# A planned attention and mixture-of-experts layer: new durations and due times, larger transfers through DRAM, one bank of value sums for two head groups

## What was changed

Three things change together.

1. **Transfers.** Each part of q and k is now stored as often as there are pieces that want it (`store_pieces`: six DMAs per store, of 64 partitions each, 64, 128 or 192 KB), so that the pieces lie in DRAM as they stand in QA and KA. A load is then two DMAs of 48 partitions, 384 KB each, where it was 12 of 8 partitions. The order of the pairs and of the columns of the q and k weights (and of `head_sel`) is changed to fit.
2. **One bank for two groups.** VA has the values of a head in columns 16 to 24 of its 32. Odd groups use these 32 columns, even groups the 32 that begin 16 later, so that an even group's sums fall in rows 0 to 8 of a head's 32 rows and an odd group's in rows 16 to 24. Both add up in the same bank. `oevac`, `oT` and `ocopy` run once for two groups: 16 times where it was 32, the copy with 288 columns instead of 144.
3. **The order.** Almost all durations in `work()`, the lags (LAG by the engine of what is waited for), and the tables OFF, STAY, PERIOD, UNIT_T and AHEAD have other values, and a table SHIFT moves the due time of single kinds. So the order of all engines' lists and the banks change.

The number and size of all matmuls but the transposes of OS stay as they are.

```diff
-PART_PAIRS = [(0, 0), (0, 1), (1, 0), (1, 1), (0, 2), (2, 0)]
+PART_PAIRS = [(0, 1), (0, 0), (0, 2), (1, 0), (1, 1), (2, 0)]
+Q_PIECES = [slice(0, 3), slice(3, 5), slice(5, 6)]
+K_PIECES = [slice(1, 6, 2), slice(0, 5, 4), slice(2, 3)]
...
+LAG = {"pe": 0.24, "dve": 0.16, "act": 0.17, "pool": 0.15, "sp": 0.15}
...
+ON = {"act": ("evac", "expa", "oevac", "et", "aTe", "xhe", "sco", "relu", "sq", "cTe", "devac", "whigh"),
+      "pe": ("fill", "max", "mT", "exp", "pv", "oT", "aT", "proj", "xT", "logits", "up", "dn", "cT", "yT"),
+      "pool": ("rstd1", "split", "tailw", "ao", "rstd2", "parts"),
+      "sp": ("xload", "kst", "kld", "qst", "qld", "xres", "rows", "cst", "bc", "yst")}
...
-        W[name] = (eng, us, [x if len(x) == 2 and isinstance(x[0], tuple) else (x, 0.15) for x in behind if x])
+        W[name] = (eng, us, [x if len(x) == 2 and isinstance(x[0], tuple) else (x, LAG[kind_engine(x[0])]) for x in behind if x])
...
-            put(("stats1", b, h), "dve", 1.15, (("xload", b), 4.4))
-        put(("aggr1", b), "dve", 1.4, ("stats1", b, 1))
+            put(("stats1", b, h), "dve", 0.8, (("xload", b), 3.5))
+        put(("aggr1", b), "dve", 0.85, ("stats1", b, 1))
...
-            put(("evac", b, c), "act", dict(l=0.3, s=0.62).get(c, 1.05), (("fill", b, c), 0.2))
+            put(("evac", b, c), "act", dict(l=0.2, s=0.55).get(c, 0.91), (("fill", b, c), 0.24))
...
-        put(("kst", b), "sp", 1.85, ("ksplit", b, 1), later(old("kld", b - 1, PIECES - 1), 2.0))
-        for j in range(PIECES):
-            put(("kld", b, j), "sp", 0.6, (("kst", b), 1.8), old2("expa", b - 2, 1, NG - 1, len(EXP_UNITS[1]) - 1))
...
+        put(("kst", b), "sp", 3.9, ("ksplit", b, 1), later(old("kld", b - 1), 4.5))
+        put(("kld", b), "sp", 0.7, (("kst", b), 1.9), old2("expa", b - 2, 1, NG - 1, len(EXP_UNITS[1]) - 1))
...
+            put(("qst", b, w), "sp", 3.9, ("qsplit", b, w, 1), later(old("qld", b - 1, w), 4.5))
+            put(("qld", b, w), "sp", 0.7, (("qst", b, w), 1.9), old("expa", b - 1, w, NG - 1, len(EXP_UNITS[w]) - 1))
...
-                    put(("expa", b, w, g, n), "act", 1.04, (("exp", b, w, g, n), 0.2))
+                    put(("expa", b, w, g, n), "act", 0.91, (("exp", b, w, g, n), 0.25))
...
-                    put(("pv", b, w, g, k), "pe", 0.12 + nt * 1.72e-3, ("expa", b, w, g, need - 1),
-                        *((turn("oevac", m - 1), ("evac", b, "s")) if k == 0 else ()))
...
+                    put(("pv", b, w, g, k), "pe", 0.03 + nt * 1.66e-3, ("expa", b, w, g, need - 1),
+                        *((turn("oevac", m2 - 1, NG // 2), ("evac", b, "s")) if k == 0 and g % 2 == 0 else ()))
+                if g % 2 == 0:
+                    continue
+                put(("oevac", b, w, half), "act", 0.48, (("pv", b, w, g, len(PV_STEPS[w]) - 1), 0.2), turn("oT", m2 - 1, NG // 2))
+                put(("oT", b, w, half), "pe", 0.44, ("oevac", b, w, half), old("ao", b - 1, w))
+                put(("ocopy", b, w, half), "dve", 0.4, (("oT", b, w, half), 0.24))
...
-            put(("relu", b, u), "act", 0.62, (("up", b, u), 0.2))
-            put(("sq", b, u), "act", 0.65, ("relu", b, u))
+            put(("up", b, u), "pe", 0.7, ("xle", b, w), ("wlow", 0), used, unit("dn", m - NHB))
+            put(("relu", b, u), "act", 0.48, ("up", b, u))
+            put(("sq", b, u), "act", 0.51, (("relu", b, u), 0.13))
...
-                put(("had", b, u), "dve", 0.72, ("sq", b, u), (("bc", b, routed_of(u)), 2.2))
...
+                put(("had", b, u), "dve", 0.58, (("sq", b, u), 0.24), (("bc", b, routed_of(u)), 2.4))
...
-SWITCH, STAY = 0.1, 20.0
-STARTUP, PERIOD = 40.0, 105.0
-OFF = {"att0": 0.0, "att1": 55.0, "ffn0": 79.0, "ffn1": 192.0, "prep": -38.0, "post": -16.0, "max": -37.0}
-UNIT_T = 4.0
-AHEAD = {"pe": 0.1, "dve": 0.0, "act": 0.1, "pool": 0.0, "sp": 0.0}
+SWITCH, STAY = 0.09, 4.9
+STARTUP, PERIOD = 40.0, 103.4
+OFF = {"att0": -46.6, "att1": 49.2, "ffn0": 109.3, "ffn1": 163.9, "prep": -51.0, "post": -32.9, "max": -44.2}
+UNIT_T = 3.8
+AHEAD = {"pe": 0, "act": 0.19, "dve": 0, "pool": 0.38, "sp": 0.29}
+SHIFT = {"mT": -13.9, "pv": 6.3, "dn": 25.0, "had": 4.6, "red": -9.3, "fill": -5.8, "mfin": 13.6, "rows": 3.0, "ocopy": -9.6, "exp": -5.6, "oT": -4.2}
...
+    return stage_due(name) + SHIFT.get(name[0], 0.0)
...
+        if kind in ("oevac", "oT", "ocopy"):
+            g = 2 * g + 1
...
-        VA = sb("VA", [P, NS // P, NH, 32])
+        VA = sb("VA", [P, NS // P * NH * 32 + 16])
+        VAH = VA[:, 0:NS // P * NH * 32].rearrange("p (c h x) -> p c h x", h=NH, x=32)
...
-        Qd = nc.dram_tensor("q_parts", [NW, 3, 2, HS, NPAIR, WIN], bf16, kind="Internal").ap()
+        Qd = nc.dram_tensor("q_parts", [NW, 2, PIECES, HS, NPAIR, WIN], bf16, kind="Internal").ap()
         Cd = nc.dram_tensor("combine", [NW, NE, WIN], f32, kind="Internal").ap()
-        Kd = nc.dram_tensor("k_parts", [3, 2, HS, NPAIR, NS], bf16, kind="Internal").ap()
+        Kd = nc.dram_tensor("k_parts", [2, PIECES, HS, NPAIR, NS], bf16, kind="Internal").ap()
...
+            def store_pieces(dst, parts, pieces, signal):
+
+                for a, js in enumerate(pieces):
+                    for e in range(2):
+                        to = dst[e, js].rearrange("j d q s -> (d q) j s")
+                        _, n, size = to.shape
+                        sp.dma_start(to, parts[HALF * e:HALF * e + HALF, a].unsqueeze(1).to_broadcast([HALF, n, size])).then_inc(signal, 16)
+
             def store_k(b):
                 sp.wait_ge(s_ksplit, b + 1)
                 if b:
-                    sp.wait_ge(s_ka, 16 * 2 * PIECES * b)
-                for a in range(3):
-                    sp.dma_start(Kd[a].rearrange("e d q s -> q (e d) s"), Kparts[:, a, :]).then_inc(s_kd, 16)
-
-            def load_k(b, j):
-                if j == 0:
-                    sp.wait_ge(s_kd, 48 * b + 48)
-                    if b >= 2:
-                        sp.wait_ge(s_expa, EXPN * (b - 1))
-                        sp.wait_ge(s_red, MAXN * (b - 1))
+                    sp.wait_ge(s_ka, 32 * b)
+                store_pieces(Kd, Kparts, K_PIECES, s_kd)
...
+            def load_k(b):
...
+                    r = HALF * e
+                    sp.dma_start(KA[r:r + ROW_CONST, b % 2, :, :], Kd[e].rearrange("j d q s -> (j d) q s")).then_inc(s_ka, 16)
...
-                    ins = act.activation(VA[:, :, :, 0:HS], full[:, 0:WIN].rearrange("p (c h d) -> p c h d", c=4, d=HS), ACT.Copy)
+                    ins = act.activation(VAH[:, :, :, 16:16 + HS], full[:, 0:WIN].rearrange("p (c h d) -> p c h d", c=4, d=HS), ACT.Copy)
...
-                m = (b * NW + w) * NG + g
-                if k == 0:
...
+                m = ((b * NW + w) * NG + g) // 2
+                if k == 0 and g % 2 == 0:
...
+                    v0 = 32 * (NH * c + G * g + h) + 16 * (1 - g % 2)
                     ins = pe.matmul(opsum[32 * h:32 * h + 32, t0 - WIN * w:t0 - WIN * w + nt],
-                                    VA[:, c, G * g + h, :], PT[:, pv_number(b, w, g, k) % NPT, h, 0:nt],
-                                    start=(c == 0), stop=(c == 2 * w + 1), skip_group_check=True)
+                                    VA[:, v0:v0 + 32], PT[:, pv_number(b, w, g, k) % NPT, h, 0:nt],
+                                    start=(c == 0 and g % 2 == 0), stop=(c == 2 * w + 1 and g % 2 == 1), skip_group_check=True)
...
-                    dve.tensor_copy(ATT[:, tiles(w), G * g:G * g + G, :],
-                                    single("oT", b, w, g).rearrange("p (i h d) -> p i h d", i=WT, h=G)[:, :, :, 0:HS + 1]).then_inc(s_ocopy, 1)
+                    dve.tensor_copy(ATT[:, tiles(w), 2 * G * g:2 * G * g + 2 * G, :].rearrange("p i (s h) d -> p i s h d", s=2),
+                                    single("oT", b, w, g).rearrange("p (i h s d) -> p i s h d", i=WT, h=G, s=2)[:, :, :, :, 0:HS + 1]
+                                    ).then_inc(s_ocopy, 1)
```

More of the change, by code:

```diff
@@ L156, in work @@
                 old("ksplit", b - 1, 1) if a == 0 else old("evac", b - 1, "s"))
-            put(("sums", b, a), "dve" if first else "pool", 2.3 if first else 2.9, ("tails", b, a))
+            put(("sums", b, a), "dve" if first else "pool", 2.0 if first else 3.0, ("tails", b, a))
         for k in range(2):
-            put(("ksplit", b, k), "dve", 1.15, ("sums", b, 0), later(old("kst", b - 1), 2.0), ("ksplit", b, 0) if k else None)
+            put(("ksplit", b, k), "dve", 1.1 if k else 1.65, ("sums", b, 0), later(old("kst", b - 1), 2.0), ("ksplit", b, 0) if k else None)
@@ L210, in work @@
             prev = None
             for kind, eng, us, *more in chain:
-                put((kind, b, w), eng, us, (prev, 0.2) if prev else None, *more)
+                put((kind, b, w), eng, us, prev, *more)
                 prev = (kind, b, w)
@@ L657, in _ @@
                 sp.wait_ge(s_out[w], 16 * B)
[L658 to L659 removed]
+                sp.wait_ge(s_qd[w], 96 * B)
+            sp.wait_ge(s_kd, 96 * B)
         @block.gpsimd
```

125 lines of the change are left out of this document (61 added, 64 removed).

## What the kernel has to compute

```python
x = x + attention(layernorm(x))
x = x + moe(layernorm(x))

# attention: 16 heads of 8 channels
q, k, v = split(x @ W_attn.T)
# sets: all aligned blocks of 4, 8, 16, ... 1024 tokens; K, V = sums of k, v over a set
logits = q . K * scale for sets that end at or before t, and q . (sum of k over t's own partial block of 4)
out = softmax(logits) @ V  (the partial block with its own value sum)
return out @ W_proj.T

# moe: 32 experts of 64, 6 chosen per token out of the 4 best of 8 groups, weights from sigmoids
h = relu(x @ up.T) ** 2 * combine
return h @ down + relu(x @ shared_up.T) ** 2 @ shared_down.T
```

## Where the time went without the edit

| | |
|---|---|
| median of 3 runs | 697.29 us |
| lowest and highest run | 695.19, 701.6 us |
| the profiled execution | 699.56 us, its span 697.6 us |
| instructions | 10796 |
| mean granted TensorE clock | 0.924 |
| DMA | 58.75 MB, mean 84 GB/s |

### One profiled run, no edit

How to read it: one execution, slowest core, us unless ns; L and a number is a source line. 1 busy time by engine, 2 the same in 40 slices (tenths; PEclk the granted TensorE clock), 3 DMA queues, 4 the chain that set the end, 5 groups by cost and what they waited for, 6 DMA issues and landing times.

```text
span 697.6 us, 10796 instructions
## 1 busy us (share of the span) xinstructions
PE 580.4 (83%) x3632; PEld 284.3 (41%) x3632; DVE 441.1 (63%) x1079; ACT 385.3 (55%) x559; POOL 122.2 (18%) x275
## 2 busy tenths in 40 slices
PE   2347888789988895899999884989998889899987
PEld 1143234344443333343555343334454343355543
DVE  2729886764798695557658782656757873335633
ACT  1211446657554472775665561666664468785665
POOL 2401225211201441111000720021010210100000
PEclk9855889979999996999999996899999999999999
DMA  7351000533512025143151243034243200244253
GB/s 167 86 175 47 4 3 2 158 97 97 118 46 66 17 89 106 47 80 105 61 167 62 80 105 71 10 76 115 66 137 105 67 17 9 81 158 125 74 179 94
DMA packets 44634, 58.75 MB, mean 84 GB/s; under 512 B 8388, under 2 KB 26084, under 8 KB 43300
## 3 DMA queue, kind: packets, MB, share of 16 engines
q1 hardware_dynamic: 44580, 58.07, 29.3%
HBM read 50.31 MB, written 7.34 MB: 83 GB/s over the span
## 4 chain that ended last, share of the span: by engine, by line
PE 56%; DVE 22%; ACT 7%; issue 7%; DMA 5%; SPq 3%; POOL 1%; DVEq 0%; ACTq 0%; POOLq 0%
PE sums_ps L1022 15%; PE ring L1010 11%; DVE MXR L1124 11%; PE sums_ps L954 9%; PE ring L961 3%; PE ring L938 3%; PE ring L876 3%; ACT PT L782 3%; DVE H L1223 3%; PE ring L933 2%; PE ring L916 2%; DMA QA<-q_parts 2%; PE ring L989 2%; DMA WB<-combine 1%; PE ring L910 1%
## 5 line engine op out<-in xcount | busy, mean ns | idle before, releaser
L782 ACT ACTIVATE PT<-ring 128x1024 f32<-128x1024 f32 x160 | 157.3, 1029 | 119.8 <-PE ring L938 119.0
L1124 DVE TENSOR_REDUCE MXR<-ring 128x4 f32<-128x1024 f32 (+2 forms) x192 | 175.1, 949 | 73.3 <-PE ring L916 72.6
L1022 PE MATMUL sums_ps<-H,wdown 128*128 128x512 f32 x288 | 148.8, 614 | 10.5 <-DVE H L1223 10.1
L1223 DVE TENSOR_TENSOR H<-RV,WB 128x512 f32<-128x512 f32 x128 | 89.4, 706 | 81.2 <-ACT RV L793 69.9
L840 ACT ACTIVATE RV<-ring 128x512 f32<-128x512 f32 x144 | 84.6, 594 | 72.3 <-PE ring L1010 69.9
L954 PE MATMUL sums_ps<-PT,VA 128*32 128x512 f32 (+1 forms) x768 | 92.9, 576 | 0.4 <-ACT PT L782 0.2
L1010 PE MATMUL ring<-XH,WUH 128*128 128x512 f32 x144 | 88.5, 615 | 1.1 <-ACT RV L840 0.6
L793 ACT ACTIVATE RV<-RV 128x512 f32<-128x512 f32 x128 | 79.2, 628 | 2.6
L910 PE MATMUL ring<-KS,QS 64*128 64x64 bf16 (+1 forms) x384 | 40.0, 219 | 45.8 <-issue 14.3
L938 PE MATMUL ring<-QA,KA 54*128 54x512 bf16 (+1 forms) x384 | 61.8, 363 | 6.5 <-ACT PT L782 4.1
L1022 PEld LDWEIGHTS sums_ps<-H,wdown 128*128 128x128 f32 x288 | 47.5, 189 | 47.2 <-DVE H L1223 28.3
(11 more groups left out here) (128 smaller groups left out, 688.6 us busy)
## 6 DMA issues: line engine op xcount, KB each, us to landing
WB<-combine SPq DMA_DIRECT2D x256, 128.0 KB, 2.9
QA<-q_parts SPq DMA_DIRECT2D x96, 64.0 KB
q_parts<-Qparts SPq DMA_DIRECT2D x24, 128.0 KB
KA<-k_parts SPq DMA_DIRECT2D x48, 64.0 KB
XP<-in_x_dram SPq DMA_DIRECT2D x4, 512.0 KB, 6.8
X<-in_x_dram SPq DMA_DIRECT2D x4, 512.0 KB, 5.4
out_dram<-OT SPq DMA_DIRECT2D x8, 256.0 KB, 3.1
k_parts<-Kparts SPq DMA_DIRECT2D x12, 128.0 KB
```

What stands on the lines that cost most here:

```text
L782: act.activation(dst, src, ACT.Exp, scale=SCALE).then_inc(s_expa, 1)
L1022: pe.matmul(dsum, wdown[:, CHUNKS[n], :], H[:, m % NHB, :], start=(n == 0), stop=(n == NCH - 1)).then_inc(s_dn, 1)
L1124: ins = dve.reduce_max(MXR[:, g, i, :, q0:q0 + nq], pair("max", b, w, g, n)[:, :, at:at + ns * nq].rearrange("p e (q s) -> p e q s", s=ns) ...
L1223: dve.tensor_tensor(H[:, m % NHB, :], RV[:, m % NRV, :], WB[:, r % NWB, :], ALU.mult).then_inc(s_had, 1)
```

## Timing with the edit

New time over old: 0.948, so faster.

The kernel after takes 659.09 us (median of 4 runs, 658.45 to 661.04), the kernel before 696.24 us on the same chip. The ratio is 0.948, with the 95% interval 0.945 to 0.952: 37 us less, where 54 were forecast. The profiled execution took 658.45 us with a span of 656.4 us; the one before took 699.56.

A forecast was written before the change was run, and what follows sets the result against it. No engine is full; TensorE's fixed-order queue sets the end, with stretches paced by VectorE. Terms of -54.4 us from the profiled 699.6 give 645.2, less 2.3 for the median: 643 us, range 610 to 684.

The forecast's parts named there:

- the case that I called the likeliest: Whole kernel: all terms together give 643 us, spanning 628 to 658; chance 0.47.
- start: Ahead of the first maxima: less issue time for K and Q window 0, -3.1 us (0 to -5).
- three gaps: TensorE's idle stretches ahead of batches 1 to 3 (4.6, 6.4, 9.3 us) all go: -20.3 us (bounds -9 and -20.3).
- clock: Behind the three gaps: TensorE no longer runs at about half clock, -10 us (bounds -4 and -12.2).
- transposes, with changes of tiling: TensorE: half of the OS transposes go, -8 us (bounds -4 and -11); more changes of tiling at value steps, +3.
- short waits, with the end: TensorE: a quarter of 52.9 us of short waits goes, -14 (-35 to +15); experts kept for the end, -2.
- No clock at 0.5 from 110 us on: Sign on TensorE: its granted clock no longer falls to 0.5 from 110 us on.
- No stretch over 3 us: Sign that the gaps are gone: no stretch over 3 us without TensorE behind 60 us.
- B: Rival: the order works better, winning all of the clock, 35 us of short waits, 11 of transposes; 614 us, chance 0.18.
- C: Rival: the order wins nothing, its short waits stay; 663 us, or 668 with new changes of tiling; chance 0.14.
- D: Rival: doubled stores hold loads up, landings stay 9 us, gaps lose only 3.1 us of issue; 662 or 669 us, chance 0.11.
- E: Rival: attention runs ahead of the experts, each later batch losing 24 us like the opening; 715 us, slower than before; chance 0.10.

The follow-up runs named there:

- shared bank's kernel: Kernel before with its order and transfers; only the value sums of two head groups share one bank: 695.8 us, ratio 0.998.
- kernel planned anew: Kernel after, its plan given the landings and durations of its traces, all due times chosen again, batch 1's statistics behind the first maxima: 617.8 us, ratio 0.893.

## Looking back

### Why the prediction was right or wrong

The direction held and 659.1 us lies in the range of 610 to 684, just outside the 628 to 658 of the case that I called the likeliest. The size was 54.4 us by my sum where the profiled executions differ by 41.1. By its own terms:

| step | predicted | measured |
|---|---|---|
| start | -3.1 | +0.2 |
| three gaps | -20.3 | -12.0 |
| clock | -10 | -4.6 |
| transposes, with changes of tiling | -8 + 3 | -9.5 |
| short waits, with the end | -14 - 2 | -15.3 |

The measured column comes from the two profiles: idle time up to 50 us (33.6 and 33.8); the gaps 20.3 and 8.3; clock and work from the table of the experiments; the rest of the idle time behind 50 us, 83.6 - 20.3 = 63.3 before and 56.3 - 8.3 = 48.0 after. It adds up to -41.2.

This table says where time went, not what took it away. My sum gave the order 13 of the 54 us (-14 + 3 - 2) and the rest to the transfers, the bank and the clock. The runs give all of those 5 of the 37 us in the old order; the other 31 come only with the new one. That the total came near is in good part luck: it was added up from parts that can't be had one by one.

**The start failed.** I took only issue time off (ten loads fewer) and saw that landing wasn't slow there. But issue time sets nothing here: from 38 to 56 us the engines are 0.99 busy at 219 GB/s, with the doubled stores of both windows and the load of x among the traffic, and the first `max` comes at 51.4 us, where it was 50.2. (The last 1.2 us may be scatter: with the shared bank and the old transfers it came at 51.4 too.) On top of it the statistics of batch 1 wait for x. I never listed what stood ahead of the first maxima on VectorE. The end of the kernel doesn't show it, though: with the statistics moved it takes 657.2 us.

**The transfers: the mechanism was right, the size was not.** Over the same stretch, 38 to 56 us, the share of the DMA engines rose from 0.56 to 0.99, as said, and it is 0.97 to 1.09 in the gaps. The rule of the Trainium skill (DMA: Bandwidth & Descriptors, "Why a DMA increments its semaphore by 16 and not by 1") that both sides' outer dimensions set how many engines a DMA gets agrees with this trace. QA's loads landed in 6.3 us (median) where I had 5, and 6.2 "with all of" the traffic among them: the two thirds that I took of it was a guess, and the whole was right. With the engines full the small transfers are late too, which no term had: 5.64 us for 6 KB of maxima at a share of 1.07, where 1.91 did at 0.03, and this ends the first gap. The second and third gap are short, though not gone.

**Adding the gaps up was the wrong step.** I wrote that the transfers alone, in the old order, would give up to 18 us of the gaps. The runs say nothing measurable for the transfers alone and 5 us for them and the bank together, though the third gap did shrink there. What comes sooner at a wait waits longer, as the gap at 410.6 us of the shared bank's kernel shows; and the work between two batches was ordered for the old arrival. My sum held in about two thirds of its size only because the new order came with it. What it could have been read from: each gap of the earlier trace rows ends with the first `max` of a batch (L910), which is simply the next piece in TensorE's list. Nothing behind it could start, so where the list has it counts too, and not only when the load lands.

**The clock** came out at half its price. Between 265 and 500 us 0.07 x 203.38 = 14 us came back, as forecast. But the gaps at 143.8 and 257.4 us are still followed by 0.65 and 0.66, and two other stretches fell, 105 to 265 us from 0.96 to 0.93 and 500 to 600 from 0.98 to 0.95. "No clock at 0.5 from 110 us on" failed: the 10 us from 506.2 on are at 0.50, and so are 6.7 us from 192.1 on, and none of the gaps that I priced stands ahead of these. "No stretch over 3 us" failed once (3.3 us).

**Transposes and copies were right**: 64 matmuls of 10.1 us where it was 21.4, so -11.3, and 16 copies of 455 ns where I took 450 between 304 and 608. That the order decides whether this is won, I had only as "-4 to -11"; in the old order, alone, it is nothing.

**Changes of tiling.** In TensorE's list 286 changes became 395. Single rows of the kernel after still show the price: the two records of a down product that follow without a wait take 0.86 us behind their own tiling (median of 90) and 1.06 behind another (median of 50), a value step of 256 columns 0.43 (8) and 0.57 (24). That is 0.14 to 0.20 us for a change and more than my 0.11; 109 changes would be 15 to 22 us. The total doesn't show them: the work is 535.1 us after, 536.1 in the old order with 286 changes and both other edits. So my +3 was near enough, though not for its reason. The Trainium skill (TensorEngine Tiling (Array Packing), "Key Properties") has it that a change of tiling mode drains TensorE; single matmuls here agree, and the sum shows no cost of it above some 2 us. Why both hold stays open; so does why the kernel planned anew needs 10.9 us less work with 331 changes.

**The order's own waits were right in size (-15.3 against -16) by luck.** A quarter of the short waits was a guess. I gave as its reason that the plan would know better durations; those alone gave 704.5 us, and 13 us only together with the new due times. What carries it is the due time of one kind, `dn`: without its shift the change is gone (692.2 us). I had it in the diff, and the trace had the clue: L1022 waited 10.5 us for H on TensorE, its weight loads 28.3. I read these as small shares of 117 us of idle time and not as the head of a queue that everything else stands behind. My argument that an evacuation's 0.48 + 0.13 in the new plan meets the 0.601 of the trace took the wrong lag as well: 0.13 stands between `relu` and `sq`, and behind `oevac` it is 0.17.

**The rivals.** B (614) was out of reach for this order, but not for the kernel: planned anew it takes 617.8. C (663 to 668) comes nearest in time, and its cause is refuted: the order won its waits, the gaps and the clock fell short. D (landings of 9 us, share 0.5) is refuted by the share of 1.0 and the 6.3 us. E (attention runs ahead, TensorE under 75%) rested on a misreading: `att0` of the table OFF is read nowhere in due(), so the experts' due time moves from 79 to 109 us behind the attention's, not to 156. It didn't come: from 105 to 265 us TensorE is 87% busy as before, from 265 to 500 us 97%.

### What to carry to other kernels

Where each engine runs a fixed list, look for the instruction whose data come through several other engines and ask how long behind its producer the list asks for it: in the new plan, one number that moves the down products later is the difference between 692 and 656 us. Don't price a wait from its own length: what is saved ahead of it is given back in it unless the list has other work there, so parts that are made together should be tried in each other's absence before they are added up. After a plan is changed, read the landings and durations from the new trace and plan again; here that, with all due times chosen anew, gave as much again (659 to 618 us).
